# Expert blocks: the first product turned round with its weights fetched per block, and two accumulating scatters in flight

**Profile.** One profiled execution on the slowest core, in us unless ns is written; L12 is line 12 of the kernel. 1 busy time (PEld: TensorE's weight loads), 2 busy tenths in 40 slices (PEclk: granted clock), 3 DMA queues, 4 the chain that ended last, 5 costly groups with the idle time before them and its releaser, 6 DMA issues. The chain is left out here.

```text
span 2546.5 us, 31625 instructions
## 1 busy us (share of the span) xinstructions
PE 2041.3 (80%) x9702; PEld 1564.3 (61%) x9702; DVE 1590.2 (62%) x4786; ACT 1075.1 (42%) x1493; POOL 812.0 (32%) x2288
## 2 busy tenths in 40 slices
PE   5899985999999998789999999999835113059995
PEld 4677764777777785567776677667625113036663
DVE  3655577566565542678877788878898756223332
ACT  4333322333333324777677767777742001012221
POOL 0000000000000001666677666776671000533333
PEclk9999997999999999899999999999967565579998
DMA  3111110111111113111111111211000082223332
GB/s 114 41 59 59 59 58 22 53 59 59 58 46 57 58 59 98 41 61 50 57 52 63 59 54 45 63 63 50 23 5 5 5 305 67 89 71 60 58 59 36
DMA packets 64358, 152.73 MB, mean 60 GB/s; under 512 B 7105, under 2 KB 48513, under 8 KB 63617
## 3 DMA queue, kind: packets, MB, share of 16 engines
q1 hardware_dynamic: 53136, 135.58, 16.6%
q0 software_dynamic: 10992, 14.61, 3.5%
HBM read 123.36 MB, written 26.81 MB: 59 GB/s over the span
## 5 line engine op out<-in xcount | busy, mean ns | idle before, releaser
L496 PE MATMUL bank<-Xf,adj 128*128 128x257 f32 x1352 | 350.9, 392 | 0.0
L496 PE MATMUL bank<-X,adj 128*128 128x257 f32 x1352 | 349.0, 387 | 0.0
L557 ACT COPY L<-bank 128x512 f32<-128x512 f32 (+1 forms) x416 | 190.8, 515 | 370.9 <-PE bank L513 370.7
L566 ACT ACTIVATE AT<-bank 128x512 f32<-128x512 f32 (+1 forms) x364 | 196.3, 571 | 325.7 <-PE bank L452 324.5
L464 PE MATMUL bank<-Xa,AT 128*128 128x256 f32 x1352 | 325.0, 383 | 3.7 <-ACT AT L566 3.7
L464 PE MATMUL bank<-X,AT 128*128 128x256 f32 x1352 | 323.0, 379 | 0.0
L496 PEld LDWEIGHTS bank<-Xf,adj 128*128 128x128 f32 x1352 | 250.3, 192 | 93.2 <-issue 59.5
L496 PEld LDWEIGHTS bank<-X,adj 128*128 128x128 f32 x1352 | 246.3, 189 | 90.2 <-issue 56.9
L340 POOL MEMSET st<- 128x1 f32 x52 | 5.1, 98 | 916.5 <-ACT E L588 891.9
L464 PEld LDWEIGHTS bank<-Xa,AT 128*128 128x128 f32 x1352 | 249.6, 193 | 34.2 <-ACT AT L566 4.9
L464 PEld LDWEIGHTS bank<-X,AT 128*128 128x128 f32 x1352 | 246.9, 190 | 29.5
(11 more groups left out here) (359 smaller groups left out, 3538.1 us busy)
## 6 DMA issues: line engine op xcount, KB each, us to landing
adj<-in_adjT SPq DMA_DIRECT2D x104, 832.0 KB, 4.6
xgs<-xg SPq DMA_DIRECT2D x59, 129.0 KB, 2.1
h_dram<-hb SPq DMA_DIRECT2D x52, 128.0 KB, 4.7
W1e<-in_W1e SPq DMA_DIRECT2D x1, 4096.0 KB, 22.0
W2e<-in_W2e SPq DMA_DIRECT2D x1, 4096.0 KB, 31.5
Xf<-in_x SPq DMA_DIRECT2D x1, 3328.0 KB, 12.5
hx<-h_dram SPq DMA_DIRECT2D x26, 128.0 KB, 4.5
xs<-h_dram SPq DMA_DIRECT2D x1, 3328.0 KB, 13.0
```

What stands on the lines that cost most here:

```text
L496: last = pe.matmul(psR[n % 2][:, 0:D + 1], adj[:, j // HALF, j % HALF, :], (X0 if n < T else Xf1)[:, j, :], start=(j == 0), stop=(j == T - 1))
L557: act.copy(L[:, :].rearrange("p (j s n) -> p j s n", s=2, n=P)[:, g0:g0 + n, side, :], psL[side][:, 0:n * P].rearrange("p (j n) -> p j n", ...
L566: act.activation(AT[:, n % NAT, 0:w, :], psT[n % 2][:, 0:w * P].rearrange("p (y n) -> p y n", y=w), ACT.Relu).then_inc(t_ev, 1)
```

**Timings so far.**

| | us |
|---|---|
| time, median of 3 | 2551.7 |
| profiled execution | 2548.21 |
| its span | 2546.5 |
| TensorE busy in the span | 2041.3 |
| first product (L1234), 236 passes | 112.5 |
| second product (L1253), 472 passes | 111.5 |
| turns of the hidden tile (L1245), 236 | 37.7 |
| turns of the input (L1225), 118 | 23.1 |
| issuing of the scatters on GpSimd (L1339), 59 | 91.7 |

**Reference program.**

```python
logits = xn @ Wr + br                      # (3327, 8)
top_vals, top_idx = top_k(logits, 2)       # two experts a row
w_full = softmax(top_vals) spread over the 8 experts
for e in range(8):
    h = gelu(xn @ W1[e] + b1[e])           # (.., 256) @ (256, 512)
    y_e = h @ W2[e] + b2[e]                # (.., 512) @ (512, 256)
    y = y + y_e * w_full[..., e, None]
```

**Patch.** The first product is made as `h^T`: the weights `W1` of the block's expert stand still in 128x128 pieces and the turned block moves past them (128 columns), so the result comes out turned as the second product wants it, and the four turns and the tile `hpre` go. The bias is then one value per partition and goes into the Gelu, which is made in four pieces. `W1` is no longer held for all experts. Each block's 512 KB are fetched by SyncE into one of three buffers. TensorE's second product comes one block after the first instead of two.

The scatters count on two semaphores by turns. Scatter b waits for b-2, and, by a number worked out in the routing stage (`done_i`), for every block of an earlier expert. Lanes that hold no row write to spare rows of `out`, of which there are now two sets.

```diff
-        W1e = sb2("W1e", [P, DK, E8, HID])
         W2e = sb2("W2e", [P, HC, E8, D])
-        b1b = sb2("b1b", [P, E8, HID])
+        b1c = sb2("b1c", [P, E8, HC])
...
+                link(dve.tensor_tensor(tmp_b[:, :, :], past[:, :, :], by_block(blocks[:, 0:E8]), ALU.mult))
+                link(dve.tensor_reduce(blk[:, 2, :], tmp_b[:, :, :], AX.X, ALU.add))
+                dve.tensor_scalar(blk[:, 3, 0:NBLK:2], blk[:, 2, 0:NBLK:2], 0.5, -0.25, ALU.mult, ALU.add)
+                link(dve.tensor_scalar(blk[:, 3, 1:NBLK:2], blk[:, 2, 1:NBLK:2], 0.5, 0.25, ALU.mult, ALU.add))
+                link(dve.tensor_scalar(blk[:, 3, :], blk[:, 3, :], MAGIC, -MAGIC, ALU.add, ALU.add))
+                link(dve.tensor_scalar(done_i[:, :], blk[:, 3, :], float(P // 8), float(P // 8), ALU.mult, ALU.max))
...
+                pool.iota(ids[:, :], [[0, (NBLK + 1) // 2], [P, 2]], base=NP, channel_multiplier=1)
...
+        b1u = sb2("b1u", [P, 2, HC])
+        W1u = sb2("W1u", [P, WBUF, DK, HID])
...
+                def weights(b):
+                    e = sp.value_load(exp_i[0:1, b:b + 1], min_val=0, max_val=E8 - 1)
+                    if b >= WBUF:
+                        sp.wait_ge(up_ps, b - WBUF + 1)
+                    sp.dma_start(W1u[:, b % WBUF, :, :],
+                                 a["W1e"][bass.ds(e, 1), :, :, :].rearrange("a p k h -> p (a k) h")).then_inc(w_up[b % WBUF], 16)
+
+                for b in range(WBUF):
+                    weights(b)
                 for b in range(NBLK):
                     r0 = sp.value_load(row_i[0:1, b:b + 1], min_val=0, max_val=E8 * PITCH + (SPARE - 1) * P)
                     if b >= XBUF:
                         sp.wait_ge(x_tp, b - XBUF + 1)
                         sp.wait_ge(x_cp, b - XBUF + 1)
                     sp.dma_start(xgs[:, b % XBUF, :], xg[bass.ds(r0, P), :]).then_inc(g_in[b % XBUF], 16)
+                    if b >= XBUF and b - XBUF + WBUF < NBLK:
+                        weights(b - XBUF + WBUF)
+                for b in range(NBLK - XBUF + WBUF, NBLK):
...
+                    weights(b)
...
                 def up(b):
                     e = pe.value_load(exp_i[0:1, b:b + 1], min_val=0, max_val=E8 - 1)
                     pe.wait_ge(x_te, b + 1)
-                    if b >= 2:
-                        pe.wait_ge(up_ev, b - 1)
-                    for k in range(DK):
-                        last = pe.matmul(psH[b % 2][:, :], xgT[:, b % 2, k, :],
-                                         W1e[:, k, bass.ds(e, 1), :].rearrange("p a h -> p (a h)"),
-                                         start=(k == 0), stop=(k == DK - 1))
-                    last.then_inc(up_ps, 1)
-                    return e
-
-                def turn_hidden(b):
-                    pe.wait_ge(up_ev, b + 1)
+                    pe.wait_ge(w_up[b % WBUF], 16 * (b // WBUF + 1))
                     if b >= 2:
                         pe.wait_ge(h_ev, b - 1)
                     for c in range(HC):
-                        last = pe.transpose(psG[b % 2][:, c * P:(c + 1) * P], hpre[:, b % 2, c * P:(c + 1) * P], idn[:, :])
-                    last.then_inc(h_tp, 1)
+                        for k in range(DK):
+                            last = pe.matmul(psH[b % 2][:, c * P:(c + 1) * P],
+                                             W1u[:, b % WBUF, k, c * P:(c + 1) * P],
+                                             xgT[:, b % 2, k, :], start=(k == 0), stop=(k == DK - 1))
+                    last.then_inc(up_ps, 1)
+                    return e
 
                 def down(b, e):
                     pe.wait_ge(h_ev, b + 1)
...
 
                 of = {}
                 turn_in(0)
-                for b in range(NBLK + 2):
+                for b in range(NBLK + 1):
                     if b + 1 < NBLK:
                         turn_in(b + 1)
                     if b < NBLK:
                         of[b] = up(b)
-                    if 0 <= b - 1 < NBLK:
-                        turn_hidden(b - 1)
-                    if 0 <= b - 2:
-                        down(b - 2, of.pop(b - 2))
+                    if b >= 1:
+                        down(b - 1, of.pop(b - 1))
...
                 def hidden(b):
-                    act.wait_ge(h_tp, b + 1)
+                    act.wait_ge(up_ps, b + 1)
+                    act.wait_ge(b_cp, b + 1)
                     if b >= 2:
                         act.wait_ge(dn_ps, b - 1)
-                    act.activation(gT[:, b % 2, :, :], psG[b % 2][:, :].rearrange("p (c n) -> p c n", c=HC),
-                                   ACT.Gelu).then_inc(h_ev, 1)
+                    for c in range(HC):
+                        last = act.activation(gT[:, b % 2, c, :], psH[b % 2][:, c * P:(c + 1) * P], ACT.Gelu,
+                                              bias=b1u[:, b % 2, c:c + 1])
+                    last.then_inc(h_ev, 1)
 
                 take_in(0)
-                for b in range(NBLK + 1):
+                for b in range(NBLK):
                     if b + 1 < NBLK:
                         take_in(b + 1)
-                    if b >= 1:
-                        hidden(b - 1)
+                    hidden(b)
...
-                def biased(b):
+                def bias(b):
                     e = dve.value_load(exp_i[0:1, b:b + 1], min_val=0, max_val=E8 - 1)
-                    dve.wait_ge(up_ps, b + 1)
                     if b >= 2:
-                        dve.wait_ge(h_tp, b - 1)
-                    dve.tensor_tensor(hpre[:, b % 2, :], psH[b % 2][:, :],
-                                      b1b[:, bass.ds(e, 1), :].rearrange("p a h -> p (a h)"), ALU.add).then_inc(up_ev, 1)
+                        dve.wait_ge(h_ev, b - 1)
+                    dve.tensor_copy(b1u[:, b % 2, :],
+                                    b1c[:, bass.ds(e, 1), :].rearrange("p a c -> p (a c)")).then_inc(b_cp, 1)
                     return e
...
-                        dve.wait_ge(added, 16 * (b - 1))
+                        dve.wait_ge(added[b % 2], 16 * (b // 2))
...
+                    if b == 1:
+                        pool.wait_ge(added[0], 16)
+                    elif b >= 2:
+                        earlier = pool.value_load(done_i[0:1, b:b + 1], min_val=16, max_val=16 * NBLK)
+                        pool.wait_ge(added[b % 2], 16 * (b // 2))
+                        pool.wait_ge(added[1 - b % 2], earlier)
                     pool.wait_ge(y_ok, b + 1)
-                    if b >= 1:
-                        pool.wait_ge(added, 16 * b)
                     pool.indirect_dma_start(
                         out=out, out_offset=bass.IndirectOffsetOnAxis(ap=ids[:, b:b + 1], axis=0),
-                        in_=ys[:, b % 2, :], in_offset=None, compute_op=ALU.add).then_inc(added, 16)
-                pool.wait_ge(added, 16 * NBLK)
-
-
-_OUT = ((NP + P, D), "float32")
+                        in_=ys[:, b % 2, :], in_offset=None, compute_op=ALU.add).then_inc(added[b % 2], 16)
+                pool.wait_ge(added[0], 16 * ((NBLK + 1) // 2))
+                pool.wait_ge(added[1], 16 * (NBLK // 2))
...
-        "W1e": g["L0_ffn_W1"].reshape(E8, DK, P, HID).transpose(2, 1, 0, 3),
+        "W1e": g["L0_ffn_W1"].reshape(E8, DK, P, HID).transpose(0, 2, 1, 3),
...
-        "b1": np.broadcast_to(g["L0_ffn_b1"], (P, E8, HID)),
+        "b1": g["L0_ffn_b1"].reshape(E8, HC, P).transpose(2, 0, 1),
```

More of the change, by code:

```diff
@@ L42 @@
 XBUF = 4
+WBUF = 3
 LEAD = (2, 4)
@@ L966, in build @@
         valid = sb2("valid", [P, NBLK], I32)
-        ids = sb2("ids", [P, NBLK], I32)
+        ids = sb2("ids", [P, NBLK + NBLK % 2], I32)
+        done_i = sb2("done_i", [P, NBLK], I32)
         row_i = sb2("row_i", [P, NBLK], I32)
@@ L985, in _ @@
                 sp.dma_start(brs[:, :], a["br"]).then_inc(f_v, 16)
-                sp.dma_start(b1b[:, :, :], a["b1"]).then_inc(f_v, 16)
+                sp.dma_start(b1c[:, :, :], a["b1"]).then_inc(f_v, 16)
                 sp.dma_start(b2b[:, :, :], a["b2"]).then_inc(f_v, 16)
-                sp.dma_start(W1e[:, :, :, :], a["W1e"]).then_inc(f_w, 16)
                 sp.dma_start(W2e[:, :, :, :], a["W2e"]).then_inc(f_w, 16)
@@ L1000, in _ @@
                 sp.wait_ge(f_xo, 16)
-                sp.wait_ge(f_w, 32)
+                sp.wait_ge(f_w, 16)
             @block.gpsimd
@@ L1021, in _ @@
                 pool.iota(lane[:, :], [[0, 1]], base=0, channel_multiplier=1, allow_small_or_imprecise_dtypes=True)
-                pool.iota(ids[:, :], [[0, NBLK]], base=NP, channel_multiplier=1)
+                pool.iota(ids[:, :], [[0, (NBLK + 1) // 2], [P, 2]], base=NP, channel_multiplier=1)
                 pool.iota(xs[:, :, D:D + 1].bitcast(I32), [[P, T], [0, 1]], base=0, channel_multiplier=1).then_inc(f_k1, 1)
@@ L1199, in build @@
         xgT = sb2("xgT", [P, 2, DK, P])
-        hpre = sb2("hpre", [P, 2, HID])
         gT = sb2("gT", [P, 2, HC, P])
+        b1u = sb2("b1u", [P, 2, HC])
+        W1u = sb2("W1u", [P, WBUF, DK, HID])
```

(29 more changed lines are left out.)

**Outcome.** Faster: a run takes 1.8% less time than it did.

The changed kernel takes 2503.6 us (median of 4 runs, 2502.45 to 2504.8); the kernel before took 2550.87 us in the runs taken with it (2549.44 to 2553.15). The ratio is 0.9817, 95% interval 0.9805 to 0.9829: 1.8% faster. The span of the profiled execution fell from 2546.5 to 2502.8 us, by 43.7 us.

The account below looks back on a forecast made before the run. TensorE was to bound the expert stage at 3.7 us a block. Saving 47 us there and 2 from the shorter pipeline, less 5 at the start and 2 for collisions, makes 42: 2510 us, range 2496 to 2534.

Parts of the forecast that it names:

- The first product in 16 passes would take 1.76 us: On TensorE in the expert stage: 16 passes of 128 columns, one weight load each 0.11 us, take 1.76 us.
- TensorE would be the bound at 3.7 us: In the expert stage: TensorE needs 1.76 + 1.73 + 0.22 = 3.7 us a block and becomes the bound.
- Two scatters in flight would halve the ring to about 2.3 us: In the expert stage: the chain of waits through accumulating scatters falls from 4.50 to about 2.3 us a block.
- Two output buffers would cover the places where scatters still go singly: At the seven changes of expert, where the scatter chain is not halved, two output buffers should cover the wait.
- The weights would cost 1.96 us of the DMA engines a block, 3.7 with the rest: In the expert stage: 512 KB at the gathers' 267 GB/s take 1.96 us, beside 1.7 us already busy: 3.7 us.
- 2 us back for collisions: In the expert stage: 2 us of the saving are given back for collisions on the DMA engines.
- 5 us lost at the start, 2 regained by the shorter pipeline: Expert stage: about 5 us lost to three weight blocks queued before the first gather; about 2 us saved by shorter pipeline.
- The smaller loads of the routing stage give nothing: In the routing stage: the dropped loads lie beside VectorE's work and save nothing.
- The sum was 42 us: Whole kernel: the savings less the losses make 42 us, giving 2510 us.
- the ring itself: In the expert stage before the change: the chain of waits from scatter to scatter takes 4.50 us, 3.75 the scatter.
- 47 us from the blocks: In the expert stage: 59 x (4.50 - 3.7) = 47 us saved.
- The rival, in which the DMA engines carry the weights badly and a block takes 5.0 us: Expert stage: small packets queue behind weights, a block takes 5.0 us, the kernel 2581 us; chance of slower 0.10.

**Why the prediction was right, and which steps of it missed.**

The forecast was 2510 us, range 2496 to 2534, and the kernel takes 2503.6 us, against 2550.87 before. Two limits lay close together, and the change removed both. Before, each block waited for a ring, a closed chain of waits, through the accumulating scatter of the block before it: 4.60 us per block, averaged over 58 intervals. Just beneath lay TensorE's 4.10 us of work. With two scatters allowed in flight and nothing else changed, the kernel took 2518.9 us against 2546.97 on the same chip, and a block 4.08 us. With the product turned and its weights fetched, but the scatters one by one, it took 2618.75 us. Only together do they give 3.755 us a block. Intervals between scatters, in us:

| | scatters one by one | two in flight |
|---|---|---|
| product as before, W1 resident | 4.60 | 4.08 |
| product turned, W1 fetched per block | 5.75 | 3.755 |
| product turned, no fetches after three blocks | 4.54 | 3.725 |

Read down the right column, each number is TensorE's work. Read down the left column, each is roughly the landing of one scatter (3.8, 5.2 and 3.8 us, counted from the start of its issue) plus 0.75 us from the landing to the start of the next. That is the main cause: the wait for the scatter before set the pace, and TensorE's shortened work sets it now, which is 58 x 0.844 = 48.9 us, less 5.2 us by which the first scatter starts later.

The 0.75 us lie between the landing and the start of GpSimd's next instruction. The views put VectorE's write of `ys` into them, and the end of the kernel before shows that it is not in the ring:

```profile
2528.33 1.55 POOL L1339 DMA_INDIRECT out<-ys,ids  x1 [2.97 <-DVE ys L1318]
2532.26 0.35 DVE L1318 TENSOR_SCALAR ys<-yb,wgt 128x256 f32<-128x256 f32 x1 [3.63 <-DMA out<-ys,ids]
2532.89 1.55 POOL L1339 DMA_INDIRECT out<-ys,ids  x1 [3.00 <-DVE ys L1318]
2537.46 1.55 POOL L1339 DMA_INDIRECT out<-ys,ids  x1 [3.02 <-DMA out<-ys,ids]
```

The write at 2532.26 is the one for the last scatter, which starts 4.85 us after its end. VectorE writes nothing between the last two scatters, yet they are 4.57 us apart, and the pair before is 4.56 apart. With two in flight this differs. The landing of scatter b-2 releases the write of `ys` for block b, and scatter b waits for that write. The chain of waits of the changed kernel:

```profile
2318.56 5.93 DMA out<-ys,ids
2324.62 0.36 DVE ys L1334
2325.05 0.49 issue
2325.53 0.22 POOLq L1354
2325.76 5.75 DMA out<-ys,ids
```

From the landing at 2318.56 + 5.93 = 2324.49 to the next scatter on that buffer it is 1.27 us: 0.13 to VectorE's start, 0.36 of writing, and 0.78 until GpSimd's instruction starts.

Point by point:

- **The first product in 16 passes would take 1.76 us.** It took 1.79, by the same mechanism. An early stage of the same kernel had the form (128x128 weights, 128 columns moving), and four loads in 0.52 us there gave the pace of 0.11 us. The Trainium skill, page "TensorE: Matmul & The Clock Gate", section "LDWEIGHTS (loading the stationary operand)", puts a load of P columns at about P / 1.2 ns, 107 ns for 128. The trace agrees: loads start every 0.11 us, at a granted clock of 1.00, the full 2.4 GHz.
- **TensorE would be the bound at 3.7 us.** It is, at 3.73, and from 2320 to 2440 us it is busy 119.69 of 120 us.
- **Two scatters in flight would halve the ring to about 2.3 us.** This step failed, without harm. It took the scatter's 3.8 us and the 0.75 us behind it as fixed. Beside the weights one lands in 5.7 us, and 1.27 us pass before the next on its buffer, so two in flight allow a block each (5.7 + 1.27) / 2 = 3.5 us at best. The margin beneath TensorE's 3.73 is about 0.25 us and not 1.4. That TensorE was still the bound is in part luck, and it was not so everywhere: each time the expert changes, a scatter waits for the one before it, and in about half of the stage the chain of waits still runs through scatters (40.4% of it from 2240 to 2503 us).
- **Two output buffers would cover the places where scatters still go singly.** Mostly. After the first blocks, three intervals of TensorE are 4.3 us long instead of 3.73, 1.7 us in all. One follows the first scatters and the other two a change of expert. The first scatters go singly too, since the awaited count is never below one scatter.
- **The weights would cost 1.96 us of the DMA engines a block, 3.7 with the rest.** Mis-sized. The busy share from 2320 to 2440 us is 0.84 with the fetches and 0.44 without, at 3.73 us a block: 1.5 us for the weights, 3.1 in all. The rate of the gathers, which move about 0.9 KB a packet, was the wrong yardstick: the fetches move 3.6 KB a packet.
- **2 us back for collisions.** Without the fetches the intervals took 216.03 us instead of 217.78, 1.8 us less. In the whole time such a difference can't be seen: the ratio to the kernel before was 0.9822 without them and 0.9817 with them.
- **5 us lost at the start, 2 regained by the shorter pipeline.** 5.3 and 2.2. The size of the first is right by luck. The forecast took it from the time of the bytes on the DMA engines (given as 5.8 us, though three times 1.96 is 5.9). But 3.4 of the 5.3 us go by while SyncE issues the three fetches, and only 2.0 us are the later landing of the first gather.
- **The smaller loads of the routing stage give nothing.** From VectorE's first work there to the first write to `xg` it is 116.18 us before and 116.16 after.

The sum was 42 us, and the medians differ by 47.3. The term that was too small is the ring itself: it was taken as 4.50 us from one link of the chain, and the mean of 58 intervals is 4.60. So the intervals gave 48.9 us, collisions included, where the forecast had 47 us from the blocks less 2 for collisions: 3.9 us more. What is left lies between executions and ahead of the stage: the two profiled executions differ by only 43.4 us (2548.21 and 2504.8), with the second already 1.9 us behind when the routing begins.

One of the three long intervals shows how a late scatter can still reach TensorE. This is VectorE's timeline of the changed kernel, where the last bracket is idle time before and its releaser:

```profile
2292.97 0.35 DVE L1334 TENSOR_SCALAR ys<-yb,wgt 128x256 f32<-128x256 f32 x1 [2.77 <-DMA out<-ys,ids]
...
2294.12 0.19 DVE L1322 COPY b1u<-b1c 128x4 f32 x1 [0.49 <-issue]
```

These are ScalarE's and TensorE's rows right after it:

```profile
2294.40 1.14 ACT L1299 ACTIVATE gT<-bank,b1u 128x128 f32<-128x128 f32 x4 [4.14 <-DVE b1u L1322]
...
2295.68 1.99 PE L1270 MATMUL bank<-W2e,gT 128*128 x8 [0.30 <-ACT gT L1299]
```

VectorE waits 2.77 us for a scatter to land before it may write `ys`. The copy of the next block's bias, four values per partition that depend on no scatter, stands behind it in VectorE's order. The Gelu needs it, and the second product needs the Gelu.

The rival, in which the DMA engines carry the weights badly and a block takes 5.0 us, did not come about, but the kernel with the turned product alone shows how near it lay. There the fetches, one per 5.75 us, stretched the scatter from 3.8 to 5.2 us, and a block took 5.75 us where it takes 4.54 without fetches. The second scatter in flight takes the landing off the path, with about 0.25 us a block to spare.

**What to carry to other kernels.**

Before shortening an engine's work, find the ring that holds it: here the shorter product brought nothing while scatters went one by one, and 0.32 us a block once two could be in flight. Traffic added beside an access whose landing is waited for was paid almost in full where that access was the ring (4.54 to 5.75 us a block), and hardly at all where it was off the path (3.725 to 3.755), so ask of each new stream whose latency it will stretch. A second transfer in flight can pay even where transfers barely overlap, because the time from a landing to the next start is no longer waited for. A releaser in a profile is inferred, so compare it with what the program waits for. The pace of a new matmul form can be read from an earlier stage of the same kernel, start to start, and not from the duration of one record (278 ns here, for a pace of 112 ns).

**What the runs showed of the hardware.**

- Fetches of 512 KB every 3.73 us stretched the median landing of the scatters from 3.8 to 5.7 us, although the DMA engines were busy only 0.84 of the time. A second scatter without this traffic doesn't: the last five scatters of the changed kernel, issued after the last fetch, landed in 3.7 to 3.9 us, though the last two started 1.86 us apart. With single scatters and fetches every 5.75 us it was 5.2. Whether the step from 5.2 to 5.7 comes from the denser fetches or from the second scatter beside them stays open. The Trainium skill, page "DMA: Bandwidth & Descriptors", section "Queues, rings and completion order", says that each DMA engine takes its queues in turn, a whole packet at a time. The landings fit that, but no run here shows the turns themselves.
- The same 4.8 MB of scatters filled 30.3% of the DMA engines' time without the weights and 23.8% with them, although each landed later. Why the packets themselves were shorter stays open.
- From a landing to the start of the next scatter on GpSimd it is about 0.75 us, in the kernel before (4.50 us from start to start, 3.75 of them the landing). Where the scatter waits for VectorE's write instead, it starts about 0.78 us after the end of that write. What GpSimd does in this time stays open.
- Splitting the Gelu of 512 columns into four of 128 raised its time from 0.60 to about 1.15 us a block. The four start about 0.26 us apart ((1.14 - 0.368) / 3), which idle time on ScalarE absorbed.
